# Edge sort in batches of tiles six apart, and an edge layer of eight products over 128 rows

## The edit

Sort: a batch takes tiles t, t+6 and t+12 of a chunk instead of three neighbours. The indicator columns are stored tile by tile in that order, so the two products with `ones` read and write one contiguous stretch instead of runs of two and one columns out of three. The last of the four products, which adds the rows' beginnings, now has 128 rows (the rows past 44 are zero) instead of 44. The subtractions that split the features work on three pieces of three tiles, the minimum reads columns 6 apart instead of 18, and the batches hold other edges.

Layers: VectorE splits the means into parts before the transposes, for two steps at once, and stores high and low side by side. One transpose then gives 128 rows, the high parts above the low ones; the weights' high part stands twice in 128 rows, and the low part stands above 64 rows of zeros. Each quarter of the hidden units takes two products of 128 rows instead of three of 64. The loop of VectorE's steps is written out, and its first means and splits are put in another order.

```diff
 def rank(c):
-    rows = rank_p.rearrange("p (n t) -> p n t", t=BT)
-    hots = in_bucket[:, bass.ds(c * BIN, BIN)].rearrange("p (n t) -> p n t", t=BT)
-    nc.tensor.matmul(rank_p, tri[:, :], in_bucket[:, bass.ds(c * BIN, BIN)], start=True, stop=False)
-    for earlier in range(1, BT):
-        nc.tensor.matmul(rows[:, :, earlier:BT], ones[:, :], hots[:, :, 0:BT - earlier],
+    hots = in_bucket[:, bass.ds(c * BIN, BIN)]
+    nc.tensor.matmul(rank_p, tri[:, :], hots, start=True, stop=False)
+    for t in range(1, BT):
+        nc.tensor.matmul(rank_p[:, t * TILE_BIN:BIN], ones[:, :], hots[:, 0:(BT - t) * TILE_BIN],
                          start=False, stop=False)
-    begin = first_b[0:CHUNKS, :, 0:BUCKETS].rearrange("c s b -> c b s").unsqueeze(3).to_broadcast(
-        [CHUNKS, BUCKETS, CB, BT])
-    nc.tensor.matmul(rank_p.rearrange("p (b s t) -> p b s t", s=CB, t=BT),
-                     group_size[0:CHUNKS, bass.ds(c, 1)].to_broadcast([CHUNKS, P]), begin,
+    begin = first_b[:, :, :].rearrange("c b s -> c (b s)").unsqueeze(1).to_broadcast([P, BT, TILE_BIN])
+    nc.tensor.matmul(rank_p.rearrange("p (t n) -> p t n", t=BT),
+                     group_size[:, bass.ds(c, 1)].to_broadcast([P, P]), begin,
                      start=False, stop=True).then_inc(s_rank_p, 1)
...
-                        parts[:, :, s * BT + t, :, 1], start=(t == 0 and r % 2 == 0),
+                        parts[:, :, t * CB + s, :, 1], start=(t == 0 and r % 2 == 0),
...
 def transpose_means(g, b):
-    pe.wait_ge(s_aggt_lo, g + 1)
+    if g >= 2:
+        pe.wait_ge(s_aggt, g - 1)
+    pe.wait_ge(s_mean_lo, g // 2 + 1)
     for c in range(2):
-        at = (g * 2 + c) * FEAT
-        last = nc.tensor.transpose(aggt_p[b][:, c * NP:(c + 1) * NP], means[0:NP, at:at + FEAT],
-                                   ident[0:NP, 0:NP])
+        both = mean_parts[g // 2 % 2][0:NP, g % 2 * 2 + c, :, :].rearrange("p s f -> p (s f)")
+        last = nc.tensor.transpose(aggt_p[b][:, c * NP:(c + 1) * NP], both.bitcast(F32), ident[0:NP, 0:NP])
     last.then_inc(s_aggt_p, 1)
 
 def first_layer_edges(g, b):
-    pe.wait_ge(s_aggt_lo, g + 3)
+    pe.wait_ge(s_aggt, g + 1)
...
-        for w_part, part in ((0, 0), (1, 0), (0, 1)):
-            last = nc.tensor.matmul(h_p[b][:, at:at + NW], w1er[w_part][:, k * P:(k + 1) * P],
-                                    aggt[b][part][:, :], start=(w_part == part == 0), stop=(part == 1))
+        nc.tensor.matmul(h_p[b][:, at:at + NW], w1er[0][:, k * P:(k + 1) * P], aggt[b][:, :],
+                         start=True, stop=False)
+        last = nc.tensor.matmul(h_p[b][:, at:at + NW], w1er[1][:, k * P:(k + 1) * P], aggt[b][:, :],
+                                start=False, stop=True)
...
+def split_means(q):
+    b, n = q % 2, min(4, COLS - q * 4)
+    if q >= 2:
+        dve.wait_ge(s_aggt_p, 2 * q - 2 + PAIR)
+    whole = means[0:NP, q * 4 * FEAT:(q * 4 + n) * FEAT].rearrange("p (c f) -> p c f", f=FEAT)
+    high, low = mean_parts[b][0:NP, 0:n, 0, :], mean_parts[b][0:NP, 0:n, 1, :]
+    nc.vector.tensor_copy(high, whole).then_inc(s_mean_hi, 1)
+    dve.wait_ge(s_mean_hi, q + 1)
+    nc.vector.tensor_tensor(low, whole, high.bitcast(F32), ALU.subtract).then_inc(s_mean_lo, 1)
```

More of the change, by code:

```diff
@@ L41 @@
 BATCHES = CHUNKS * CB
-HALF_T = CT // 2
+HALF_S = CB // 2
 HALF_C = CHUNKS // 2
@@ L54 @@
 GROW = SLOTS * PART
-SUPERS = (-(-(FULL + 1) // BT) * MOST_GROUPS + BUCKETS * (P - 1)) // P
+LAST_EDGES = [sum(P if t < FULL - (CHUNKS - 1) * CT else PART_ROWS if t == FULL - (CHUNKS - 1) * CT else 0
+                  for t in range(s, CT, CB)) for s in range(CB)]
+MOST_ROWS = (CHUNKS - 1) * CB * MOST_GROUPS + sum((n + BUCKETS * (GROUP - 1)) // GROUP for n in LAST_EDGES)
+SUPERS = (MOST_ROWS + BUCKETS * (P - 1)) // P
 SUPER_PAIRS = -(-SUPERS // 2)
@@ L79 @@
 BIN = BUCKETS * CT
+TILE_BIN = BUCKETS * CB
 BANK_COLS = 512 // ROW
@@ L185, in build @@
         scan = [edge_sb(f"scan{a}", [P, CB, PAD + E1]) for a in range(2)]
-        first_b = edge_sb("first_b", [P, CB, E1], BF16)
+        first_b = edge_sb("first_b", [P, BUCKETS, CB], BF16)
         first_u = edge_sb("first_u", [P, CB, E1], U8)
@@ L240, in build @@
         w2r = [sb(f"w2_{part}", [P, KH * DIM], F32R) for part in ("high", "low")]
-        w1er = [sb(f"w1e_{part}", [FEAT, HID], F32R) for part in ("high", "low")]
-        w1e_raw = sb("w1e_raw", [FEAT, HID])[:, :]
+        w1er = [sb(f"w1e_{part}", [P, HID], F32R) for part in ("high", "low")]
+        w1e_raw = sb("w1e_raw", [P, HID])[:, :]
         h_ctx = ExitStack()
@@ L249, in build @@
         means = sb("means", [P, COLS * FEAT])
-        aggt = [[sb(f"aggt{b}_{part}", [FEAT, NW], F32R) for part in ("high", "low")] for b in range(2)]
+        mean_parts = [sb(f"mean_parts{b}", [P, 2 * 2, 2, FEAT], F32R) for b in range(2)]
+        aggt = [sb(f"aggt{b}", [P, NW], F32R) for b in range(2)]
         h_r = [[sb(f"h{b}_{part}", [P, KH * NW], F32R) for part in ("high", "low")] for b in range(2)]
@@ L273, in build @@
         y_p = [bank(4 + b) for b in range(2)]
-        aggt_p = [bank(6 + b, NW)[0:FEAT, :] for b in range(2)]
+        aggt_p = [bank(6 + b, NW) for b in range(2)]
         s_fill = sem("s_fill")
@@ L334, in build @@
         s_aggt = sem("s_aggt")
-        s_aggt_lo = sem("s_aggt_lo")
+        s_mean_hi = sem("s_mean_hi")
+        s_mean_lo = sem("s_mean_lo")
         s_h_p = sem("s_h_p")
@@ L470, in _ @@
             super_turn(0)
-            sp.dma_start(w1e_raw, w1[DIM:DIM + FEAT, :]).then_inc(s_w2, 16)
+            for half in range(2):
+                sp.dma_start(w1e_raw[half * FEAT:(half + 1) * FEAT, :], w1[DIM:DIM + FEAT, :]).then_inc(s_w2, 16)
             sp.dma_start(w2_raw.rearrange("p (k n) -> p k n", n=DIM), w2.rearrange("(k p) n -> p k n", p=P)
@@ L549, in _ @@
                     in_=payload[s][:, :], in_offset=None).then_inc(s_sent[s], 16)
-            pool.wait_ge(s_w2, 2 * 16)
+            pool.wait_ge(s_w2, 3 * 16)
             for high, whole in ((w1er[0], w1e_raw), (w2r[0], w2_raw)):
                 nc.gpsimd.tensor_copy(high[:, :], whole).then_inc(s_w_hi, 1)
-            for n, (low, whole, high) in enumerate(((w1er[1], w1e_raw, w1er[0]), (w2r[1], w2_raw, w2r[0]))):
-                pool.wait_ge(s_w_hi, n + 1)
-                nc.gpsimd.tensor_tensor(low[:, :], whole, high[:, :].bitcast(F32), ALU.subtract).then_inc(s_w_lo, 1)
+            nc.gpsimd.memset(w1er[1][:, :].bitcast(F32), 0.0).then_inc(s_w_hi, 1)
+            for n, (low, whole, high) in enumerate(((w1er[1][0:FEAT, :], w1e_raw[0:FEAT, :], w1er[0][0:FEAT, :]),
+                                                    (w2r[1][:, :], w2_raw, w2r[0][:, :]))):
+                pool.wait_ge(s_w_hi, 3)
+                nc.gpsimd.tensor_tensor(low, whole, high.bitcast(F32), ALU.subtract).then_inc(s_w_lo, 1)
             pool.wait_ge(s_b2, 16)
@@ L663, in save_aggt @@
                 act.wait_ge(s_h_p, g + 1)
-                nc.scalar.copy(aggt[b][0][:, :], aggt_p[b]).then_inc(s_aggt, 1)
+                nc.scalar.copy(aggt[b][:, :], aggt_p[b]).then_inc(s_aggt, 1)
             def relu(g, b):
@@ L787, in sort_batch @@
                 pe.wait_ge(s_pay, c * CB + (s + 1))
-                if s * BT % HALF_T == 0:
-                    pe.wait_ge(s_low, c * 2 + (s * BT // HALF_T + 1))
+                if s % HALF_S == 0:
+                    pe.wait_ge(s_low, c * 2 + (s // HALF_S + 1))
                 parts = attr_buf[a][:, :, :, :].bitcast(BF16).rearrange("p h t (f w) -> p h t f w", w=2)
@@ L922, in _ @@
                 nc.vector.memset(sscan[a][:, :], 0.0).then_inc(s_supers, 1)
+            nc.vector.memset(first_b[:, :, :], 0.0).then_inc(s_supers, 1)
             nc.vector.memset(row_of[:, :, 0:1], 0.0).then_inc(s_supers, 1)
@@ L942, in _ @@
             dve.wait_ge(s_bucket, 2)
-            hots = in_bucket.rearrange("p (c b t) -> p c b t", b=BUCKETS, t=CT)
+            hots = in_bucket.rearrange("p (n b s) -> p n b s", b=BUCKETS, s=CB)
             for h in range(0, CHUNKS, HALF_C):
                 for b in range(BUCKETS):
-                    nc.vector.tensor_scalar(hots[:, h:h + HALF_C, b, :],
-                                            bucket.rearrange("p (c t) -> p c t", t=CT)[:, h:h + HALF_C, :], float(b), None,
-                                            ALU.is_equal).then_inc(s_bucket, 1)
+                    nc.vector.tensor_scalar(hots[:, h * BT:(h + HALF_C) * BT, b, :],
+                                            bucket.rearrange("p (n s) -> p n s", s=CB)[:, h * BT:(h + HALF_C) * BT, :],
+                                            float(b), None, ALU.is_equal).then_inc(s_bucket, 1)
             nc.vector.scalar_tensor_tensor(work, src_f, -2.0, node_c, ALU.mult, ALU.add).then_inc(s_node, 1)
@@ L953, in _, with plane @@
             nc.vector.tensor_scalar(node_at[:, :], work, 1.0, None, ALU.add).then_inc(s_node, 1)
+            def plane(a, part, h):
```

(48 more changed lines are left out.)

## The computation

```python
sums = jax.ops.segment_sum(edge_attr, src, num_segments=n)            # n = 6250 nodes
counts = jax.ops.segment_sum(jnp.ones((E,), edge_attr.dtype), src, num_segments=n)
edge_attr_agg = sums / jnp.maximum(counts, 1.0)[:, None]
combined = jnp.concatenate([x, edge_attr_agg, u[zeros]], axis=1)       # 256 + 64 + 128
h = jax.nn.relu(combined @ W1 + b1)                                    # hidden 512
x = layernorm(x + h @ W2 + b2)                                         # 256
```

## The kernel as it stood

| | us |
|---|---|
| median of 3 runs (lowest, highest) | 872.68 (872.31, 873.77) |
| the profiled execution: its own time | 871.94 |
| its span in the trace | 870.2 |
| TensorE busy, whole span | 787.6 (91%) |
| VectorE, ScalarE, GpSimd busy | 717.0, 491.3, 409.0 |
| first and last addition into `z` (25 steps) | 748.4, 864.0 |
| in a quiet step: normalization ends; the DMA engines are busy | 827.50; about 828.3 to 829.8 |

### Its profile

How to read it: one execution, slowest core, us unless ns; L and a number is a source line. 1 busy time by engine, 2 the same in 40 slices (tenths; PEclk the granted TensorE clock), 3 DMA queues, 4 the chain that set the end, 5 groups by cost and what they waited for, 6 DMA issues and landing times.

```text
span 870.2 us, 32583 instructions
## 1 busy us (share of the span) xinstructions
PE 787.6 (91%) x11466; PEld 733.2 (84%) x11467; DVE 717.0 (82%) x2328; ACT 491.3 (56%) x998; POOL 409.0 (47%) x403
## 2 busy tenths in 40 slices
PE   5677998999999999999999579898897987999996
PEld 3366898999999999999999579898897987999995
DVE  8499987999898899989986088888888886577785
ACT  1134556665665666566657345555554552678775
POOL 3045666677666677776776120000001000678883
PEclk9779999999999999999999989999999998899999
DMA  9243688667766776776674399999997770011111
GB/s 196 69 155 121 184 175 225 191 190 208 216 192 194 208 212 187 204 218 192 197 206 151 106 298 276 274 282 280 281 272 234 224 240 19 22 52 50 58 57 63
DMA packets 169532, 156.16 MB, mean 179 GB/s; under 512 B 111428, under 2 KB 151493, under 8 KB 169370
## 3 DMA queue, kind: packets, MB, share of 16 engines
q1 hardware_dynamic: 152602, 102.20, 43.2%
q0 software_dynamic: 16896, 53.54, 18.6%
HBM read 95.34 MB, written 60.37 MB: 179 GB/s over the span
## 4 chain that ended last, share of the span: by engine, by line
PE 81%; DVE 10%; DMA 3%; issue 3%; ACT 2%; SPq 0%; DVEq 0%; ACTq 0%; POOL 0%; POOLq 0%
PE ps L794 29%; PE ps L849 22%; PE ps L726 9%; PE ps L901 8%; PE ps L885 5%; DVE onehot L1145 2%; DVE perm L1055 2%; PE ps L781 2%; PE ps L777 1%; PE ps L717 1%; DMA sorted_rows<-payload,idx 1%; PE ps L743 1%; DVE pre L1039 1%; DVE picked L1042 1%; PE ps L775 1%
## 5 line engine op out<-in xcount | busy, mean ns | idle before, releaser
L547 POOL DMA_INDIRECT sorted_rows<-payload,idx x264 | 299.4, 1134 | 175.9 <-ACT payload L595 98.4
L794 PE MATMUL ps<-attr_buf,perm 128*128 128x198 bf16 x3168 | 311.6, 256 | 15.0 <-DVE perm L1055 13.4
L595 ACT CAST payload<-ps 128x792 bf16<-128x792 f32 x264 | 213.8, 831 | 183.8 <-PE ps L794 177.9
L794 PEld LDWEIGHTS ps<-attr_buf,perm 128*128 128x128 bf16 x3168 | 291.1, 97 | 30.0 <-DVE perm L1055 14.5
L1055 DVE TENSOR_SCALAR perm<-place_of,pos 128x512 bf16<-128x512 int16 x792 | 246.5, 369 | 19.0 <-PE ps L794 16.8
L1145 DVE TENSOR_SCALAR onehot<-node_of,sup 128x256 bf16<-128x256 int16 x903 | 197.1, 289 | 57.2 <-DMA sup<-sorted_rows 26.9
L849 PE MATMUL ps<-sup,onehot 128*128 128x65 bf16 x6192 | 201.6, 194 | 32.4 <-DVE onehot L1145 26.1
L849 PEld LDWEIGHTS ps<-sup,onehot 128*128 128x128 bf16 x6192 | 199.1, 98 | 35.1 <-issue 35.0
L651 ACT ACTIVATE apart<-node_of,sup 128x256 bf16<-128x256 int16 x129 | 65.5, 508 | 109.0 <-PE ps L849 102.3
L574 POOL TENSOR_TENSOR h_low<-pre,h_high 128x500 fp32r<-128x500 f32 x50 | 62.2, 1263 | 112.9 <-ACT pre L675 112.9
L726 PE MATMUL ps<-xt,w1x 128*128 128x125 f32 x800 | 100.3, 279 | 4.7 <-ACT xt L600 4.7
(11 more groups left out here) (143 smaller groups left out, 645.0 us busy)
## 6 DMA issues: line engine op xcount, KB each, us to landing
sup<-sorted_rows SPq DMA_DIRECT2D x129, 396.0 KB, 4.2
attr_buf<-in_edge_attr SPq DMA_DIRECT2D x43, 576.0 KB, 5.1
xs<-in_x SPq DMA_DIRECT2D x10, 560.0 KB
out<-z SPq DMA_DIRECT2D x25, 224.0 KB
x_stage<-in_x SPq DMA_DIRECT2D x47, 112.0 KB
sorted_rows<-payload,idx POOLq DMA_INDIRECT x264
pre<-jump_d SPq DMA_DIRECT2D x1, 1560.0 KB, 10.5
pre<-first_d SPq DMA_DIRECT2D x1, 780.0 KB, 7.3
```

The costliest lines, as they stand in the source:

```text
L547: pool.indirect_dma_start(out=sorted_rows, out_offset=bass.IndirectOffsetOnAxis(ap=idx[:, n:n + 1], axis=0), in_=payload[s][:, :], in_offs ...
L595: nc.scalar.copy(payload[s][:, :].rearrange("p (r w) -> p r w", w=PART), slots_p[s % PSUM_BUFS]).then_inc(s_pay, 1)
L794: last = nc.tensor.matmul(slot_p[s % PSUM_BUFS][r].rearrange("p (h f) -> p h f", f=PLANE), places, parts[:, :, s * BT + t, :, 1], start=(t ...
```

## Forecast, written ahead of the run

The prediction took TensorE to bound both the sort stage and the layers. From 872.7 us it subtracted 14 us for the sort and 9 us for the layers, giving about 850 us, range 842 to 860.

## On the chip

Run time went down by 2.6%.

The changed kernel takes 850.07 us (median; 849.04 to 851.64) beside 872.51 us for the kernel before on the same chips: ratio 0.9744, 95% interval 0.9732 to 0.9757. The profiled execution took 849.66 us, with a span of 847.9 us.

| stretch | before, us | after, us | difference |
|---|---|---|---|
| start and sort, to the first sum per node | 499.6 | 485.1 | -14.5 |
| sums per node (first to last product) | 230.2 | 231.4 | +1.2 |
| last sum to the first addition into z | 18.6 | 15.5 | -3.1 |
| first to last addition into z, 24 steps | 115.6 (4.82 each) | 109.7 (4.57 each) | -5.9 |
| from there to the end | 6.2 | 6.2 | 0 |

What follows compares the result with a forecast made beforehand.

Steps and rivals of the forecast that it cites:

- 14 us from the sort: Sort stage: 12.6 us over 35 chunks, plus part of the nine early ones, about 14 us in all.
- 9 us from the layers: Layers: eight edge products instead of twelve leave 0.53 us less per step; 0.37 us taken for each of 25 steps.
- 0.36 forecast: Sort, per chunk: the four rank products fall from 0.96 to about 0.6 us on TensorE with 128 rows throughout.
- The strongest way to a slower kernel: Sort: VectorE's short pieces take 0.2 us more per subtraction, chunk grows 0.8 us, about 880 us; chance of slower 0.03.
- The step it pointed to: Layer step before the change: z added at 797.11, normalized until 803.94, given as about 6.7 us.
- the forecast one: Layers: floor near 4.45 us a step, from 6.7 us addition to normalized plus 2.2 us store, 8.9 us for two steps.

## Review

### Why the prediction was right

The kernel was forecast at 850 us, within 842 to 860, as 14 us from the sort and 9 us from the layers; it took 850.07 us. The main cause is the sort's rank products. With the sort's part alone the kernel took 857.49 us, 14.3 us below the kernel before on that chip, out of 22.4 us for the whole change.

- The sort was limited by TensorE, so that what its rank products lose comes off the time: this held. The four products of a chunk fell from 0.96 to 0.58 us in the timeline, and the stage from 432.1 to 417.0 us between its first and last rank product, 0.35 us a chunk against 0.36 forecast.

- The reason given for it was incomplete. The prediction put the whole saving down to 128 rows throughout, that is, to the idle gaps of 0.31 and 0.26 us at the weight loads beside the 44-row product. The four products of a chunk took 0.96 us before, 0.77 us with 128 rows alone, 0.78 us with the contiguous order of the columns alone and 0.58 us with both: half of the saving is the rows' and half the order's. In the kernel's time, with the 44 rows put back into the changed kernel it took 858.11 us, and with 128 rows alone put into the kernel before it took 864.40 us, 7.4 us less. By the profile's durations, 128 rows in both, a product with `ones` took 329 ns over strided columns and 259 over contiguous ones, and the last product 443 and 358. The prediction had not priced the order of the columns at all. Its 0.36 us held because it was a difference of two totals, 0.96 and an expected 0.6 us, which contains both causes; for the one cause that it named, the number was luck. The Trainium skill, in TensorEngine Tiling (Array Packing), section Key Properties, says that a change of the tiling mode drains TensorE. It does not say that a product of fewer rows is such a change, and no run here shows it, so why the 44-row product has its gaps stays open.

- The strongest way to a slower kernel was that VectorE's work on short pieces grows. It did not: the indicator comparisons took 256 ns instead of 257, the two subtractions of the features 748 and 744 ns instead of 751 and 744. VectorE's busy time over the whole kernel is 717.8 us, before 717.0. The price set on this case, about 880 us, does not follow from its rows: 0.8 us on top of VectorE's 8.4 us a chunk is 9.2 us, no more than the forecast left TensorE, so with 10 us more at the start it would be about 860 us.

- In the layers the prediction took 0.53 us a step off TensorE and let only 0.37 through, because the loop from addition over normalization to the store of the buffer would be about 8.9 us for two steps. (The step it pointed to reads 6.83 us from addition to normalized, not 6.7; the 6.7 is that of a quiet step.) The loop showed: quiet pairs of steps take 9.01 us, 6.58 from addition to normalized and 2.43 until the next addition, every second addition waits for the store, and the chain of work that ended last passes through a store seven times in the 24 steps. When each step wrote to its own columns, so that no buffer was waited for, the 24 steps fell from 109.7 to 107.5 us. But they did not fall to TensorE's own work: TensorE still waited 6.1 us for the low half of the hidden units from GpSimd. A floor near the forecast one exists, and a second one lies just under it.

- The mean step fell by 0.25 us, from 4.82 to 4.57, and not by 0.37 to 4.45: over 24 steps 5.9 us. About half of the shortfall is that the loop is 9.01 and not 8.9 us, and the other half that steps outside quiet pairs are longer (up to 5.64 us). The prediction also said that the new split costs VectorE what the old one did. It costs more: 15.1 us in all instead of 9.9.

- What made up for it was not in the forecast: from the last sum per node to the first addition the kernel lost 3.1 us. The first product of the edge layer came 6.6 us after the last sum instead of 7.2, and the first addition 8.9 us after that product instead of 11.5. With all means made before the first splits, as the kernel before had it, the changed kernel took 17.5 us for the stretch instead of 15.5, and all of the 2.0 us stood ahead of the first edge product. So the new order of VectorE's start is worth 2.0 us and more than makes up for the split that now stands ahead of the transposes, and the shorter edge layer is worth 2.5 us: eight products fewer at 0.21 us each are 1.7 of them, and the rest was not isolated. So that the layers' 9 us came out at 9.0 us in these marks was luck, the sum of a step gain a third below the forecast and a start gain that was left out.

### What to carry to other kernels

A short product with fewer rows between products of 128 rows left an idle gap on each side, which the profile shows as "issue" at the weight loads, and cost TensorE 0.2 us here; zero rows up to 128 removed it, and over contiguous columns they did not make the product longer (353 ns instead of 361). The order of the columns should be priced beside it: over strided columns the products were 70 to 85 ns longer each, and the four together 0.2 us. When a step of a loop gets shorter, add up the loop of its reused buffer, from write to landed store, because that can set the next pace, as it did here; and look for another engine's chain just behind it.

### What the runs showed of the hardware

**At the start of the layers the lower clock lasted longer in one kernel than in the other.** TensorE stood idle before the layers, 3.45 us before its first transposes in the kernel before and 3.89 us in the changed one, and its granted clock fell to 0.50, the lower of its two levels (1.2 GHz). Products of the edge layer then follow each other every 0.21 us instead of 0.12. In the kernel before, the windows from 737 us read:

```profile
737.00:739.00 2.00, 2.00 (x9) 2.00 (x10) 0.22 (x1) 0.00 (x0) 0.00 (x0) 0.50 0.00 0
...
745.00:747.00 2.00, 2.00 (x12) 2.00 (x11) 0.00 (x0) 1.88 (x3) 2.00 (x4) 0.50 0.00 0
747.00:749.00 2.00, 2.00 (x16) 1.81 (x16) 0.58 (x2) 1.29 (x2) 2.00 (x3) 0.91 0.04 8
```

and in the changed kernel:

```profile
722.00:724.00 2.00, 1.96 (x8) 1.57 (x9) 1.97 (x5) 0.73 (x2) 0.00 (x0) 0.50 0.00 0
724.00:726.00 2.00, 2.00 (x14) 2.00 (x14) 1.48 (x4) 0.00 (x0) 0.00 (x0) 0.66 0.00 0
726.00:728.00 2.00, 0.73 (x6) 0.55 (x6) 1.93 (x5) 1.29 (x2) 0.00 (x0) 1.00 0.00 0
```

In the three traces with edge products of 64 rows, TensorE was busy without a break from the first of them, and the clock stayed low through all 24, from 736.95 to about 743 us here, and into the second layer. In the five traces with 16 edge products of 128 rows it rose earlier: in four of them during the edge products of the second step, at about 725.4 us in the changed kernel, and in the one without buffer waits only in the pause behind them. It did not always stay up: with the 44 rows put back, the clock read 0.50 again from about 737.5 to 740.4 us, in the first step's second layer, and the stretch from the last sum to the first addition took 16.8 us instead of 15.5. An earlier rise fits the part of the start's gain that the fewer products do not explain, but no run isolated it, and none shows why the clock rose at one place and not at another.

**A subtraction of VectorE doubled beside GpSimd.** VectorE's timeline of the changed kernel shows the same instruction at the start of the layers, where GpSimd was idle, and in a later step, where GpSimd worked on its additions (from 803.37, for 1.74 us):

```profile
722.13 0.43 DVE L1214 TENSOR_TENSOR mean_parts<-means,mean_parts 125x256 fp32r<-125x256 f32 x1
...
803.37 1.74 POOL L577 TENSOR_TENSOR xs<-xs,b_all 125x256 f32<-125x256 f32 x2
803.66 0.85 DVE L1214 TENSOR_TENSOR mean_parts<-means,mean_parts 125x256 fp32r<-125x256 f32 x1
```

The old split read the means from PSUM and took 400 ns on average for half as many partitions; the new one reads both operands from SBUF and takes 739 ns on average. The Trainium skill, in SBUF — State Buffer, section Who interferes with whom, says that a VectorE instruction with two SBUF inputs contends with a GpSimd instruction that reads SBUF; the 0.43 and 0.85 us agree.
